# Spreads of the routing weights as two 64-row tiles of the array instead of one 128-row contraction

**Profile.** One profiled execution on the slowest core, in us unless ns is written; L12 is line 12 of the kernel. 1 busy time (PEld: TensorE's weight loads), 2 busy tenths in 40 slices (PEclk: granted clock), 3 DMA queues, 4 the chain that ended last, 5 costly groups with the idle time before them and its releaser, 6 DMA issues.

```text
span 656.6 us, 8460 instructions
## 1 busy us (share of the span) xinstructions
PE 636.8 (97%) x2942; PEld 513.6 (78%) x2942; DVE 446.4 (68%) x716; ACT 213.6 (33%) x379; POOL 239.5 (36%) x185
## 2 busy tenths in 40 slices
PE   7999999999999999999998998999999999999997
PEld 3777888878888878888866886778878878887887
DVE  7986766777765876756877676565665757575633
ACT  3543343322223312224222144452145135314610
POOL 2355545640000820000943056391515333351441
PEclk9999999999999999999999998999999999999999
DMA  8940000123200124100236222031140013002000
GB/s 264 405 161 1 1 0 1 33 80 102 75 13 5 48 64 152 24 12 4 72 107 205 59 77 68 17 122 55 48 141 5 16 43 134 0 32 96 2 32 34
DMA packets 42575, 46.16 MB, mean 70 GB/s; under 512 B 25072, under 2 KB 25456, under 8 KB 41904
## 3 DMA queue, kind: packets, MB, share of 16 engines
q1 hardware_dynamic: 42544, 45.76, 21.3%
HBM read 31.85 MB, written 8.39 MB: 61 GB/s over the span
## 4 chain that ended last, share of the span: by engine, by line
PE 80%; DVE 12%; issue 3%; DMA 2%; ACT 1%; POOL 1%; SPq 0%; DVEq 0%; POOLq 0%; ACTq 0%
PE bank L418 72%; DVE counts L932 3%; PE bank L348 2%; DVE seg_top L918 2%; DVE eq L920 2%; PE bank L1197 1%; PE bank L1351 1%; DMA first<-counts 1%; PE bank L1175 1%; DVE h L953 1%; PE bank L1314 1%; DMA b_raw<-in_lora_b 1%; DVE h_lo L962 1%; POOL g_tile L394 1%; PE bank L1216 1%
## 5 line engine op out<-in xcount | busy, mean ns | idle before, releaser
L418 PE MATMUL bank<-w_hi_t,h_hi 128*128 128x512 f32 x224 | 91.9, 410 | 3.3 <-DVE h_lo L962 3.0
L755 ACT ACTIVATE h_hi<-h 128x512 fp32r<-128x512 f32 x56 | 35.4, 632 | 165.9 <-DVE h L953 165.9
L418 PE MATMUL bank<-w_lo_t,h_hi 128*128 128x512 f32 x224 | 89.1, 398 | 0.0
L418 PE MATMUL bank<-w_hi_t,h_lo 128*128 128x512 f32 x224 | 88.8, 397 | 0.0
L418 PE MATMUL bank<-xT_hi,w_hi_t 128*128 128x512 f32 x224 | 87.6, 391 | 0.0
L418 PE MATMUL bank<-xT_lo,w_hi_t 128*128 128x512 f32 x224 | 87.3, 390 | 0.0
L418 PE MATMUL bank<-xT_hi,w_lo_t 128*128 128x512 f32 x224 | 87.2, 389 | 0.0
L394 POOL TENSOR_TENSOR g_tile<-g_tile,s_tile 128x512 f32<-128x512 f32 x31 | 46.3, 1493 | 93.8 <-DVE g_tile L975 48.9
L932 DVE TENSOR_TENSOR_SCAN counts<-restart,eq 128x512 bf16<-128x512 bf16 (+1 forms) x56 | 75.3, 1344 | 2.4
L918 DVE TENSOR_REDUCE seg_top<-bank 128x16 f32<-128x512 f32 (+1 forms) x64 | 39.5, 618 | 49.8 <-PE bank L1197 49.8
L669 POOL TENSOR_TENSOR prod_lo<-prod,prod_hi 128x512 fp32r<-128x512 f32 x32 | 40.6, 1292 | 57.8 <-ACT prod_hi L793 57.8
(11 more groups left out here) (191 smaller groups left out, 1301.6 us busy)
## 6 DMA issues: line engine op xcount, KB each, us to landing
w_raw<-in_w SPq DMA_DIRECT2D x28, 256.0 KB, 10.2
x_res<-in_x SPq DMA_DIRECT2D x4, 1024.0 KB, 8.4
mid_state<-g_tile SPq DMA_DIRECT2D x16, 256.0 KB, 2.1
x_tile<-mid_state SPq DMA_DIRECT2D x4, 1024.0 KB, 7.3
x_res<-mid_state SPq DMA_DIRECT2D x4, 1024.0 KB, 5.4
out<-g_tile SPq DMA_DIRECT2D x15, 256.0 KB, 2.0
x_tile<-in_x SPq DMA_DIRECT2D x3, 1024.0 KB, 5.6
b_raw<-in_lora_b SPq DMA_DIRECT2D x2, 1024.0 KB, 5.1
```

The costliest lines, as they stand in the source:

```text
L418: last = nc.tensor.matmul(dst, a, b, start=(start and n == 0), stop=(stop and n == len(mms) - 1))
L755: nc.scalar.activation(h_hi[:, it % 2, :], h[:], ACT.Copy).then_inc(h_hi_done, 1)
```

**Starting point.**

| what | value |
|---|---|
| time, median of 3 (lowest to highest) | 657.09 us (655.59 to 657.26) |
| profiled execution | 658.42 us, span 656.6 us |
| mean granted TensorE clock | 0.991 |
| TensorE matmuls busy | 636.8 us (97% of the span) |
| weight loads busy | 513.6 us (78%) |
| VectorE busy | 446.4 us (68%) |
| ScalarE busy | 213.6 us (33%) |
| GpSimd busy | 239.5 us (36%) |
| share of the chain that ended last | PE 80%, DVE 12% |
| spread matmuls | 32 of 128x512, median 393 ns each; first at 430.4 us |

**Computes.**

```python
    res_hidden = jnp.einsum('bsi,ri->bsr', x, A)
    logits = jnp.einsum('bsi,ei->bse', x, router_w)
    probs = jax.nn.softmax(logits, axis=-1)
    topw, topi = jax.lax.top_k(probs, TOP_K)
    topw = topw / (jnp.sum(topw, axis=-1, keepdims=True) + 1e-06)
    combine = jnp.sum(jax.nn.one_hot(topi, num_experts, dtype=x.dtype) * topw[..., None], axis=-2)
    delta = jnp.einsum('bse,bsr,eor->bso', combine, res_hidden, B)
    return base_out + delta * SCALING
    ...
    s = _L1_attn_ref(xn, L1_attn_Wqkv, L1_attn_bqkv, L1_attn_Wo, L1_attn_bo)
    g = _silu(_L1_ffn_ref(xn, L1_ffn_base_w, L1_ffn_base_b, L1_ffn_A, L1_ffn_B, L1_ffn_router_w))
    x = x + s * g
```

**Patch.** The routing weights stand four times in `comb` instead of twice, so that the transpose fills all 128 rows of `combT`: high, low, high, low in quarters of 32. `pick` has its pattern in all four quarters. The spread of an even group contracts over rows 0 to 63, that of an odd group over rows 64 to 127. VectorE makes two weight copies and one subtraction more per chunk; the zero fill of `combT` goes.

```diff
-        comb = few.take("comb", [P, TT, 2 * Q])
+        comb = few.take("comb", [P, TT, 4 * Q])
...
-                for q in range(2):
+                for q in range(4):
                     gp.wait_ge(pick_ready, q + 1)
                     sq = pick_raw[:].rearrange("e k (h r) -> e k h r", r=R)
                     gp.affine_select(out=sq, in_=sq, compare_op=ALU.not_equal, fill=1.0, base=-q * Q,
                                      pattern=[[-EPT, KE], [-1, EPT], [0, R]], channel_multiplier=1).then_inc(pick_ready, 1)
...
-                        nc.scalar.activation(combT[0:2 * Q, :], tr[0][0:2 * Q, :], ACT.Copy).then_inc(comb_hi, 1)
+                        nc.scalar.activation(combT[:], tr[0][:], ACT.Copy).then_inc(comb_hi, 1)
...
-                for q in range(2):
+                for q in range(4):
                     step(v.scalar_tensor_tensor(comb[:, :, q * Q:q * Q + E], top_w[:, 0], SCALING, wide(row_a),
-                                                ALU.mult, ALU.mult), q == 1)
+                                                ALU.mult, ALU.mult), q == 3)
...
-                if is_first:
-                    dve.wait_ge(up_done, CH * IT)
-                    nc.vector.memset(combT[2 * Q:P, :].bitcast(F32), 0.0).then_inc(comb_zero, 1)
...
-                nc.vector.tensor_tensor(combT[Q:2 * Q, :], tr[0][Q:2 * Q, :], combT[Q:2 * Q, :].bitcast(F32),
-                                        ALU.subtract).then_inc(comb_split, 1)
+                for q in (1, 3):
+                    lo_rows = slice(q * Q, (q + 1) * Q)
+                    last_lo = nc.vector.tensor_tensor(combT[lo_rows, :], tr[0][lo_rows, :], combT[lo_rows, :].bitcast(F32),
+                                                      ALU.subtract)
+                last_lo.then_inc(comb_split, 1)
...
-                nc.tensor.matmul(pj[kt % 2][:], pick[:, kt, :], combT[:], start=True, stop=True).then_inc(spread_done, 1)
+                part = slice(kt % 2 * 2 * Q, (kt % 2 + 1) * 2 * Q)
+                nc.tensor.matmul(pj[kt % 2][:], pick[part, kt, :], combT[part, :], start=True, stop=True).then_inc(spread_done, 1)
...
-                            combined = nc.tensor.transpose(tr[0][0:2 * Q, rows(tt)], comb[:, tt, :], ident[:])
+                            combined = nc.tensor.transpose(tr[0][:, rows(tt)], comb[:, tt, :], ident[:])
...
-                if is_first:
-                    pe.wait_ge(comb_zero, 1)
                 pe.wait_ge(comb_split, c + 1)
```

More of the change, by code:

```diff
@@ L301, in block_mask_ffn_then_attention_lora_kernel @@
         comb_tr = sem("comb_tr")
-        comb_zero = sem("comb_zero")
         comb_hi = sem("comb_hi")
@@ L442, in block_mask_ffn_then_attention_lora_kernel @@
         tr = [banks[6], banks[7]]
-        NROUTE = 19
+        NROUTE = 21
         block = ctx.enter_context(nc.Block())
@@ L618, in next_layer @@
                                      pattern=[[-EPT, KE], [-1, EPT], [0, R]], channel_multiplier=1).then_inc(pick_ready, 1)
-                gp.wait_ge(pick_ready, 3)
+                gp.wait_ge(pick_ready, 5)
                 nc.gpsimd.tensor_copy(pick[:], pick_raw[:]).then_inc(pick_ready, 1)
@@ L1399, in chunk @@
                     pe.wait_ge(base_split, KD + 1)
-                    pe.wait_ge(pick_ready, 4)
+                    pe.wait_ge(pick_ready, 6)
                 base(c, 0, 0, 1)
```

**Predicted.** TensorE, busy for 97% of the span, was taken to set the second layer's time. Overlap -3.6, visits +4.8, neighbouring transposes -0.8 and second loads +0.4 summed to +0.8 us, so 657.9 us, range 655.0 to 661.0.

**Outcome.** The edit cost 1.0% of the run time.

The changed kernel takes 663.25 us (median of 6, 660.63 to 665.1), the kernel before 656.41 us (median of 6, 655.57 to 657.96): slower by 1.0%, ratio 1.0102, 95% interval 1.0075 to 1.0129.

The account below looks back on a forecast made before the run.

Parts of the forecast that it names:

- The overlap gives 3.6 us: Second-layer spreads on TensorE: a pair's two tiles running wholly together save one pitch, 16 pairs x 0.225 = 3.6 us at most.
- A second tile's load may hold it back, 0.4 us: Spread pairs on TensorE: the second tile's weight load could add up to 1.6 us; a quarter, 0.4, was taken.
- A visit to row tiles costs 0.3 us: TensorE at each spread pair: changing the array's shape costs about 0.3 us, 16 x 0.3 = 4.8 us, priced from logits' transposes.
- The discount for neighbouring transposes: First and last pair, 8 of 16: the load beside transposes is exposed already, about 0.1 us less each, 0.8 in all.
- VectorE's second subtraction and the two weight copies cost TensorE nothing: Ahead of the spreads: the second 0.68 us subtraction ends in time, 0.2 us to spare; copies precede a transpose with slack.
- A switch costs only the 0.10 us of the late load, giving 655.0 us: Spread pairs: both tiles' loads run together, each pair gains 0.12 us, total 655.0 us; chance of faster 0.18.

**Why the prediction was wrong.**

The forecast was 657.9 us, +0.8 us, in a range that ended at 661.0; measured were 663.25 us beside 656.41 of the kernel before. Direction right, size missed by a factor of eight. Two causes make up the loss. In the traces the first is the larger, 2.4 us against 1.6; the timed runs can't rank them (tiles 3.5 us alone, selects 2.4 alone; taken out of the changed kernel, 3.3 and 4.0).

**The main cause: each pair of spreads takes TensorE into 64-row tiles and out again, and both changes of shape cost more than the overlap gives back.** With nothing but the two tiles put into the kernel before, with no added work on any other engine, it took 3.5 us more (2.0 to 5.1), 2.4 us more in the trace of the second layer. The price of a way in and a way out, read at a pair between full-height matmuls: the first tile load starts 0.32 us after the matmul ahead, where a matmul would follow after 0.225, so nothing starts for 0.1 us. The load itself isn't hidden behind a matmul (0.1 us). The next full-height load starts 0.43 us after the tile's: that 0.1, one pitch of 0.225 us, and another 0.1 us in which nothing starts. It isn't hidden either (0.34 us to the next matmul instead of 0.225). That makes 0.19 us net a pair after the 0.225 us that the overlap gives, and 0.12 to 0.17 us where transposes stand beside the pair; 2.6 us in 16 pairs, of which 2.4 show at the end, because TensorE waits less for ScalarE's exponential at one place.

The Trainium skill, TensorEngine Tiling (Array Packing), Key Properties, says that a change of tiling mode, other than a change of tile, drains TensorE. This trace agrees, on both sides: some 0.1 us in which nothing starts on the way in and again on the way out.

**The second cause: the longer building of `pick`.** Two more selects over 128x1024 on GpSimd fall into the last chunk of the first layer, where VectorE's scan then takes 1.99 us instead of 1.22 and its masking 1.45 instead of 0.67; TensorE waits 2.22 us instead of 0.67 at one place for the low part of the hidden values (4.6 instead of 3.0 in all). Alone in the kernel before, the two selects cost 2.4 us (0.9 to 3.9); taken out of the changed kernel, they leave a loss of 2.7 us (1.6 to 3.7) out of 6.7.

The Trainium skill, SBUF — State Buffer, section "SBUF: two separate sides", describes a pair of ports that VectorE shares with GpSimd, as an exclusive lock: a VectorE operation with two SBUF inputs and a GpSimd operation that reads SBUF exclude each other, and the one that starts first keeps the ports to its end. The trace agrees. The scan and the masking, with two SBUF inputs, started under a select and under the cast and ended 1.07 and 0.54 us after these; the comparison that reads PSUM kept its 0.69 us under the same selects; and a subtraction with two SBUF inputs that started 0.15 us ahead of a select (333.75) kept its 0.68 us too, while that select took 1.55 us instead of 1.17.

Of the cost of the selects 1.6 us is the wait; the rest seems to be TensorE's clock. Executions of the same kernel differ in how long it is granted half speed (1.2 GHz instead of 2.4): with the longer building alone they took 656.4 us at a mean granted clock of 0.999 or above and about 661 us at 0.992. At 0.999 or above the kernel before took 654.9 us (median of 14), so there the selects cost 1.5 us, the wait and no more. But of the four kernels with four selects 22 of 36 executions had a mean clock of 0.995 or less, of the kernel before and the three others with two selects 16 of 66. The traces show a way for that: stretches of 3.4 us (once 6.8) at half speed begin within or shortly after idle times of TensorE of 2.2 to 3.1 us, though not with each. The longer building makes a 0.67 us wait one of 2.22 us, and in one of four such traces half speed followed it 0.5 us later; after the 0.67 us wait it did in none of four. That is too few traces to call it shown.

Step by step:

- "The overlap gives 3.6 us": right at the pairs. With both spreads of a pair in one tile the stretch is 0.65 us instead of 0.43, so the overlap gives 0.22 us a pair. At the end of the second layer 3.0 us of it arrive (241.0 us with both spreads in one tile against 238.0 with two tiles), the rest goes into the one wait for the exponential.
- "A second tile's load may hold it back, 0.4 us": not so; both loads together last 0.19 us, both matmuls 0.50 us, the length of one.
- "A visit to row tiles costs 0.3 us": the step that failed in the second layer. It was priced from the logits' transposes, where the way out showed only the exposed load: the next full-height load started as their own loads ended (0.34 us after the first of them). Behind the spreads 0.1 us more shows in which nothing starts. The transposes stream 16 columns each and the spreads 512, which may be why; no run varies it. A visit costs 0.19 + 0.225 = 0.42 us between full matmuls, 6.7 us in 16 where the forecast had 4.8. The discount for neighbouring transposes, 0.1 us in half of the pairs, was too large as well: they came to 0.17 and 0.17 net against 0.19, only the pair ahead of transposes to 0.12.
- "VectorE's second subtraction and the two weight copies cost TensorE nothing": right in this kernel. Both subtractions had ended at 492.61 us, and the spreads' load started at 493.01, 0.53 us after the transposes ahead of it, the same distance as in the kernel with the tiles alone. Tiles and longer building without VectorE's added work have the changed kernel's ratio, 1.0102 both. Only with full-height spreads does the added work show, as 0.6 us (236.3 us of second layer instead of 235.7).
- The building of `pick` is not in the sum at all: the other step that failed, a cost put at nothing without a reason. It was in the diff, on an engine that is busy for 36%, ahead of the layer in question, and it was passed over; by itself it costs 2.4 us (0.9 to 3.9), and the changed kernel without it loses 4.0 us less.
- "A switch costs only the 0.10 us of the late load, giving 655.0 us": the other side that was named (its 0.12 us in 16 pairs would give 655.2). No run comes near it: each pair lost 0.12 to 0.19 us.

**What to carry to other kernels.**

Packing two short contractions into row tiles pays only if several pairs share one visit to the tiled shape: here a visit costs 0.42 us and a pair gives back 0.22, so two pairs in a row would only break even (worked out, not run). Price such a visit from a place with the same columns on both sides, and count at each end some 0.1 us in which nothing starts and one load that nothing hides.

One-time work on an idle engine is not free because the engine is idle: see which VectorE operations run at that time, whether they read two operands from SBUF, and who waits for them. And two traces are compared only in stretches with the same granted clock: here 10.2 us at half speed in one and 6.8 in the other lay ahead of the second layer, none within it.

**What the hardware showed that was not expected.**

Two weight loads for different row tiles ran side by side within 0.19 us, the time of one, so that the second tile of a pair is quite free; two loads for the same tile took 0.29 us. Changing from 128 columns of output to 64, as the transposes of the weights did before, showed no such gap: their four transposes and the matmul behind them fit in the same 0.9 us (487.86 to 488.76) in the kernel before as with 128 columns in the kernel that had the rest of the change without the tiles (485.74 to 486.64).
